# The largest key norms reach all rows by transposes on TensorE instead of by a store and a load

## The edit

`kmax_scratch`, its store and its load go, and so does the reduction of 256 numbers in each partition. For pair 0 the key maxima are written beside the query norms into `qm[:, 2:4]` and go through the same two transposes, with 4 rows where there were 2. For pairs 1 to 3 a transpose, a reduction, a copy, a transpose back and a copy are put into steps 15 to 18 of the 32 of the pair before.

```diff
-        qm = sb("qm", [P, H], F32)
-        qx = sb("qx", [P, H], F32)
+        qm = sb("qm", [P, H + 2], F32)
+        qx = sb("qx", [P, H + 2], F32)
         kmx = sb("kmx", [P, 2], F32)
-        every_k = fall[:].rearrange("p t k h -> p (t k h)")[:, 0 : 2 * P].rearrange("p (q k) -> p q k", k=2)
...
                 load_v(0)
                 stack_keys(0)
-                spread_key_max(0)
                 for c in range(1, PAIRS):
                     load_k(c)
                     load_v(c)
                     stack_keys(c)
-                    spread_key_max(c)
...
                 def turn_norms(part):
-                    heads = slice(0, 2) if part == 0 else slice(2, H)
-                    count = heads.stop - heads.start
+                    cols = slice(0, 4) if part == 0 else slice(4, H + 2)
+                    count = cols.stop - cols.start
+                    if part == 0:
+                        pe.wait_ge(k_max, 1)
...
+                def turn_key_norms(c):
+                    pe.wait_ge(k_max, c + 1)
+                    nc.tensor.transpose(psM[0][0:2, 0:P], kmx[:], ident[:]).then_inc(km_turned, 1)
+
+                def turn_key_norms_back(c):
+                    pe.wait_ge(km_chain, 2 * c)
+                    nc.tensor.transpose(psM[0][:, P : P + 2], row_bc[0:2, :], ident[0:2, 0:2]).then_inc(km_turned, 1)
...
+                        if s == 15:
+                            turn_key_norms(c)
+                        if s == 17:
+                            turn_key_norms_back(c)
...
                 def key_max(c):
                     dve.wait_ge(k_norm, c * PIECES + PIECES)
-                    need(dve, kmax_out, c * 16)
-                    nc.vector.tensor_reduce(kmx[:], psK[c % 2].rearrange("p t k -> p k t"), AX_X, ALU.max).then_inc(k_max, 1)
-
-                def largest_key(c):
-                    dve.wait_ge(kmax_in, c * 16 + 16)
-                    nc.vector.tensor_reduce(kx[:, c, :], every_k.rearrange("p q k -> p k q"), AX_X, ALU.max).then_inc(kx_made, 1)
+                    nc.vector.tensor_reduce(kmx[:] if c else qm[:, 2:4], psK[c % 2].rearrange("p t k -> p k t"), AX_X, ALU.max).then_inc(k_max, 1)
+
+                def key_norms_over_rows(c):
+                    dve.wait_ge(km_turned, 2 * c - 1)
+                    nc.vector.tensor_reduce(row_top[0:2, :], psM[0][0:2, 0:P], AX_X, ALU.max).then_inc(km_chain, 1)
+                    dve.wait_ge(km_chain, 2 * c - 1)
+                    nc.vector.tensor_copy(row_bc[0:2, :], row_top[0:2, :].to_broadcast([2, P])).then_inc(km_chain, 1)
+
+                def key_norms_in_place(c):
+                    dve.wait_ge(km_turned, 2 * c)
+                    nc.vector.tensor_copy(kx[:, c, :], psM[0][:, P : P + 2]).then_inc(kx_made, 1)
...
                 most_stats()
-                largest_key(0)
                 dve.wait_ge(gat_done, MU)
                 scale_low(LAST)
...
-                        if s == 24:
-                            largest_key(c)
+                        if s == 16:
+                            key_norms_over_rows(c)
+                        if s == 18:
+                            key_norms_in_place(c)
```

More of the change, by code:

```diff
@@ L83, in gat_then_attention @@
     src_d = nc.dram_tensor("src_scratch", (H, IB), F32, kind="Internal").ap()
-    kmax_d = nc.dram_tensor("kmax_scratch", (PAIRS, P, 2), F32, kind="Internal").ap()
     xT_v = xT.rearrange("(c p) n -> p c n", p=P)
@@ L325, in gat_then_attention @@
         k_max = sem("k_max")
-        kmax_out = sem("kmax_out")
-        kmax_in = sem("kmax_in")
+        km_turned = sem("km_turned")
+        km_chain = sem("km_chain")
         kx_made = sem("kx_made")
@@ L471, in stack_keys @@
                                 sp.dma_start(kT[c % 2][to, e, cols], part[rows, cols]).then_inc(kT_in, 16)
[L473 to L480, removed]
                 def load_w(later):
@@ L619, in key_norms @@
                     need(pe, k_max, c - 1)
+                    if c > 1:
+                        pe.wait_ge(kx_made, c - 1)
                     for t in range(PT):
@@ L645, in turn_norms @@
                         pe.wait_ge(qT_ready, 1)
-                    nc.tensor.transpose(psM[part][0:count, 0:P], qm[:, heads], ident[:]).then_inc(qm_turned, 1)
+                    nc.tensor.transpose(psM[part][0:count, 0:P], qm[:, cols], ident[:]).then_inc(qm_turned, 1)
                 def turn_norms_back(part):
-                    count = 2 if part == 0 else H - 2
+                    count = 4 if part == 0 else H - 2
                     pe.wait_ge(qn_chain, 4 * part + 3)
                     nc.tensor.transpose(psM[part][:, P : P + count], row_bc[0:count, :], ident[0:count, 0:count]).then_inc(qm_turned, 1)
+                def turn_key_norms(c):
[4 more added lines that the diff above has]
+                    nc.tensor.transpose(psM[0][:, P : P + 2], row_bc[0:2, :], ident[0:2, 0:2]).then_inc(km_turned, 1)
                 def scores(G):
@@ L1105, in key_max @@
                     dve.wait_ge(k_norm, c * PIECES + PIECES)
-                    need(dve, kmax_out, c * 16)
-                    nc.vector.tensor_reduce(kmx[:], psK[c % 2].rearrange("p t k -> p k t"), AX_X, ALU.max).then_inc(k_max, 1)
-                def largest_key(c):
-                    dve.wait_ge(kmax_in, c * 16 + 16)
-                    nc.vector.tensor_reduce(kx[:, c, :], every_k.rearrange("p q k -> p k q"), AX_X, ALU.max).then_inc(kx_made, 1)
+                    nc.vector.tensor_reduce(kmx[:] if c else qm[:, 2:4], psK[c % 2].rearrange("p t k -> p k t"), AX_X, ALU.max).then_inc(k_max, 1)
[7 more added lines that the diff above has]
+                    nc.vector.tensor_copy(kx[:, c, :], psM[0][:, P : P + 2]).then_inc(kx_made, 1)
                 def bound(c):
-                    dve.wait_ge(kx_made, c + 1)
+                    need(dve, kx_made, c)
                     dve.wait_ge(qn_chain, 4 if c == 0 else 8)
                     need(dve, shift_ready, c)
-                    nc.vector.tensor_tensor(qk[:], qx[:, 2 * c : 2 * c + 2], kx[:, c, :], ALU.mult).then_inc(qk_made, 1)
+                    nc.vector.tensor_tensor(
+                        qk[:], qx[:, 2 * c + 2 : 2 * c + 4] if c else qx[:, 0:2], kx[:, c, :] if c else qx[:, 2:4], ALU.mult
+                    ).then_inc(qk_made, 1)
                 def shift_out(c):
@@ L1164, in largest_norms @@
                 def largest_norms(part):
-                    heads, count = (slice(0, 2), 2) if part == 0 else (slice(2, H), H - 2)
+                    heads = slice(2, H) if part else slice(0, 2)
                     of = (first_squares, squares)[part]
@@ L1169, in largest_norms @@
                     dve.wait_ge(q_norms, part + 1)
-                    nc.vector.tensor_reduce(qm[:, heads], qn2[:, :, heads].rearrange("p s h -> p h s"), AX_X, ALU.max).then_inc(qn_chain, 1)
+                    nc.vector.tensor_reduce(qm[:, 4:] if part else qm[:, 0:2], qn2[:, :, heads].rearrange("p s h -> p h s"), AX_X, ALU.max).then_inc(qn_chain, 1)
                 def norms_over_rows(part):
-                    count = 2 if part == 0 else H - 2
+                    count = 4 if part == 0 else H - 2
                     dve.wait_ge(qm_turned, 2 * part + 1)
@@ L1179, in norms_in_place @@
                 def norms_in_place(part):
-                    heads, count = (slice(0, 2), 2) if part == 0 else (slice(2, H), H - 2)
+                    cols, count = (slice(0, 4), 4) if part == 0 else (slice(4, H + 2), H - 2)
                     dve.wait_ge(qm_turned, 2 * part + 2)
-                    nc.vector.tensor_copy(qx[:, heads], psM[part][:, P : P + count]).then_inc(qn_chain, 1)
+                    nc.vector.tensor_copy(qx[:, cols], psM[part][:, P : P + count]).then_inc(qn_chain, 1)
                 def masked(G):
```

## What the kernel has to compute

```python
# layer 0
hp  = einsum('nd,hdf->hnf', x, W)
e   = leaky_relu(f_src[:, :, None] + f_dst[:, None, :], 0.2)
att = softmax(where(adj > 0, e, NEG_FILL))
x   = layernorm(x + elu(concat_heads(att @ hp)))
# layer 1
q, k, vv = heads(x) * 64**-0.5, heads(x2), heads(v)
att = softmax(where(adj > 0, q @ k^T, NEG_FILL))
x   = layernorm(x + concat_heads(att @ vv))
```

## The kernel as it stood

| | |
|---|---|
| time, median of 3 runs | 567.34 us (567.07 to 567.68) |
| time of the profiled execution | 565.32 us |
| its span (slowest core, core 2) | 563.7 us |
| spans of the 8 cores | 558.4 to 563.7 us |
| busy: PE / DVE / ACT | 489.1 / 491.7 / 403.2 us |
| chain that ended last: PE / DVE / ACT / issue / DMA | 61 / 11 / 9 / 8 / 7% |
| of it, load of `fall<-kmax_scratch` | 2% |
| of it, store of `kmax_scratch<-kmx` | 1% |

### Its profile

One profiled execution on the slowest core, in us unless ns is written; L12 is line 12 of the kernel. 1 busy time (PEld: TensorE's weight loads), 2 busy tenths in 40 slices (PEclk: granted clock), 3 DMA queues, 4 the chain that ended last, 5 costly groups with the idle time before them and its releaser, 6 DMA issues.

```text
span 563.7 us, 20820 instructions; the slowest of 8 cores (558.4 to 563.7 us)
## 1 busy us (share of the span) xinstructions
PE 489.1 (87%) x8700; PEld 387.7 (69%) x8700; DVE 491.7 (87%) x599; ACT 403.2 (72%) x507; POOL 48.3 (9%) x46
## 2 busy tenths in 40 slices
PE   1799889999999998777059899999999999999991
PEld 1699879999999998766044565666656665656551
DVE  2574999999999998999178999889997999899996
ACT  2576779888877879899029786698767986666650
POOL 2000000000000000000010014110510114120200
PEclk9979999999999999889559899999999999999997
DMA  7978644000000230029210564602492062000002
GB/s 198 317 246 253 203 172 97 5 22 22 4 23 4 91 84 23 2 83 220 89 71 1 151 150 136 174 3 58 95 247 64 1 151 11 3 1 1 2 1 76
DMA packets 33275, 50.11 MB, mean 89 GB/s; under 512 B 1944, under 2 KB 19864, under 8 KB 32672
## 3 DMA queue, kind: packets, MB, share of 16 engines
q1 hardware_dynamic: 33184, 48.79, 31.7%
HBM read 39.33 MB, written 1.07 MB: 72 GB/s over the span
## 4 chain that ended last, share of the span: by engine, by line
PE 61%; DVE 11%; ACT 9%; issue 8%; DMA 7%; SPq 3%; DVEq 0%; ACTq 0%; POOLq 0%; POOL 0%
PE bank L608 14%; PE bank L586 12%; PE bank L676 9%; PE bank L694 9%; PE bank L669 6%; PE bank L680 5%; PE bank L698 4%; DMA mask_space<-in_xT 4%; DVE mask_space L1195 3%; ACT mask_space L822 3%; ACT mask_space L891 2%; SPq L471 2%; DMA fall<-kmax_scratch 2%; DVE mask_space L1188 1%; DMA kmax_scratch<-kmx 1%
## 5 line engine op out<-in xcount | busy, mean ns | idle before, releaser
L891 ACT ACTIVATE mask_space<-bank,shift 128x1024 f32<-128x1024 f32 x128 | 142.5, 1118 | 58.7 <-PE bank L680 44.6
L1195 DVE TENSOR_TENSOR mask_space<-mask_space 128x1024 f16<-128x1024 f32 x128 | 153.1, 1231 | 16.6 <-ACT mask_space L891 11.8
L608 PE MATMUL bank<-mask_space 128*128 128x65 f16 x4096 | 138.2, 195 | 17.8 <-DVE mask_space L1039 6.6
L608 PEld LDWEIGHTS bank<-mask_space 128*128 128x128 fp8e4 x4096 | 134.1, 98 | 20.0 <-issue 19.9
L822 ACT ACTIVATE mask_space<-src_space,dst_up 128x512 fp8e4<-128x512 f32 x200 | 126.2, 707 | 0.0
L694 PE MATMUL bank<-x_hi_space,mask_space 128*128 128x129 f16 x1024 | 106.6, 221 | 6.7 <-DVE mask_space L1195 6.1
L694 PEld LDWEIGHTS bank<-x_hi_space,mask_space 128*128 128x128 bf16 x1024 | 92.0, 98 | 29.2 <-issue 17.8
L698 PE MATMUL bank<-x_hi_space,mask_space 128*128 128x65 f16 x1024 | 103.2, 193 | 0.0
L698 PEld LDWEIGHTS bank<-x_hi_space,mask_space 128*128 128x128 f16 x1024 | 90.7, 98 | 11.7 <-issue 0.3
L586 PE MATMUL bank<-w_space,x_hi_space 128*128 128x128 f16 (+1 forms) x1024 | 93.4, 224 | 3.9 <-DVE w_space L1217 1.6
L586 PE MATMUL bank<-w_space,x_lo_space 128*128 128x128 f16 (+1 forms) x512 | 91.4, 223 | 0.0
(11 more groups left out here) (121 smaller groups left out, 473.8 us busy)
## 6 DMA issues: line engine op xcount, KB each, us to landing
mask_space<-in_xT SPq DMA_DIRECT2D x8, 1024.0 KB, 13.3
hp_space<-in_x2T SPq DMA_DIRECT2D x4, 2048.0 KB, 13.0
hp_space<-in_v SPq DMA_DIRECT2D x4, 2048.0 KB, 15.0
adj_space<-in_adjT SPq DMA_DIRECT2D x5, 1024.0 KB, 5.5
x_lo_space<-x_lo_space SPq DMA_DIRECT2D x16, 256.0 KB, 5.6
mask_space<-x_lo_space SPq DMA_DIRECT2D x16, 256.0 KB, 4.9
X<-in_adjT SPq DMA_DIRECT2D x3, 1024.0 KB, 6.8
src_space<-src_scratch SPq DMA_DIRECT2D x8, 256.0 KB, 4.3
```

The costliest lines, as they stand in the source:

```text
L608: last = nc.tensor.matmul(psU[h % 2][:, k, r * F1 : (r + 1) * F1], mask[k][:, n % MASKS, t * IB + r * P : t * IB + (r + 1) * P], uw[:, n / ...
L891: act.activation(E[:, G % RING, :], psS[G % 2], ACT.Exp, bias=shift[:, h : h + 1], scale=SCALE).then_inc(e_ready, 1)
L1195: nc.vector.tensor_tensor(plo[:, G % RING, :], E[:, G % RING, :], Ehi[:, G % RING, :], ALU.subtract).then_inc(plo_done, 1)
```

## On the chip

The edit hardly moved the run time (-0.49%).

The changed kernel takes 563.94 us (median of 21 executions, 560.04 to 574.68) beside 567.07 us of the kernel before in the same measurement. The ratio is 0.9951, with a 95% interval of 0.9932 to 0.9970: faster by about 2.8 us, less than half of the forecast 7.3, and outside the range of 556.5 to 563.0. A second measurement gave 562.91 beside 566.93 us, ratio 0.9935 (0.9914 to 0.9956).

The account below looks back on a forecast made before the run. The prediction took the slowest core's chain of waits through the key maxima's store and load as the bound, layer 1 by TensorE and VectorE together: 8.5 us off less 1.2 us gives -7.3 us, 560.0 us, range 556.5 to 563.0.

Parts of the forecast that it names:

- forecast 7.3: Whole kernel: 8.5 us off the maximum before costs, less 1.2 us charged in layer 1, giving -7.3 us.
- What sets the end there: Where the layers meet: without the transfers `scale_low` waits for the last gather alone, 10.6 us earlier on core 2.
- The last gathers keep their time: End of TensorE's last gather taken as 270.0 us, so `scale_low` starts at about 270.1 on core 2.
- strongest way to a slower kernel: Last gathers: SyncE's 2 MB load, issued 8 us earlier, stretches "issue" waits by 8.5 us; time 568.5 us.
- Layer 1 costs 1.2 us: Layer 1: added transposes and VectorE operations charged 0.4 us for each of three pairs; pair 0 costs nothing.
- The slowest core: Maximum over cores: core 0's gain of 7.9 us plus 0.6 us by which core 2 was behind it, 8.5 us.
- A higher clock after a shorter idle: TensorE after the idle before the warm-up products: shorter idle may leave its clock higher; counted as nothing.

## Afterwards

### Why the prediction was wrong

- **What sets the end there: right.** The prediction said that VectorE stood idle for the load of the key maxima ahead of the last head, and that about 10.6 us on one core and 7.9 us on another would go. The wait of the last head's first operation behind TensorE's last gather fell from 9.35 to 0.31 us in the mean of the 8 cores. With the store and the load left in and only the reduction of the loaded maxima moved behind the last head on VectorE, the kernel was 6.6 us faster (ratio 0.9884, 0.9851 to 0.9917). The two transfers cost only through the place of that reduction in VectorE's order.
- **The last gathers keep their time: the step that failed.** The sum took the end of the last gather from the trace of before. The change also moves SyncE's 2 MB load of the next keys to where TensorE is still gathering. From the key maxima to the last gather the cores took 15.5 us in place of 13.5, on four of eight over 17. With the load held back until the last gather it was 13.4 us, and a dead 4 MB copy in its place made a TensorE wait of 12.1 us. On the long cores the packet with TensorE's next instructions began 7.0 to 8.1 us after the load was issued, on all others at most 2.7 us after it. That delay is worth some 2.5 us on a core that is hit; the rest of its 3 to 4 us is a wait whose packet had begun before the load. The prediction had this as its strongest way to a slower kernel, as a stretch of 8.5 us; it came at 3 to 4 us on some cores and was priced at nothing in the sum.
- **Layer 1 costs 1.2 us: mis-sized.** It cost 2.1 us: the heads in which pairs 1 to 3 are prepared grew by 0.6 to 0.8 us each, the last by 0.5, and the first shrank by 0.5. With these pairs left on the store and the load, layer 1 fell from 268.9 to 266.7 us (before: 266.8). The prediction weighed the three added VectorE operations against the one removed. But the removed one (0.4 us) stood at a step where it did not show, as VectorE waited 0.57 us for ScalarE a few operations on (0.77 us without it), and the added ones (0.27 + 0.21 + 0.15 us) stand where VectorE has no idle time. A product of keys beside them also took 1.67 us where it had taken 1.22; why is not shown.
- **The slowest core: too favourable.** The prediction took the gain of the core with the least to gain in one execution, and otherwise the cores' order of that execution. In 11 executions of the kernel before the slowest core was 3.0 us above the mean core (565.1 and 562.2 us), in 6 of the changed kernel beside them 4.6 us (561.5 and 556.9). So the mean core gained 5.3 us and the slowest 3.7. Part of this is the stretched gathers, which hit single cores. Part is that a core whose gathers ended late lost less by waiting (read from the traces; no run tests it alone): in the profile before, the gathers ended over 6.2 us from the first core to the last, and what followed started over 4.1 us. Without the wait every lateness goes through. With only VectorE's order changed the slowest core was still 4.4 us above the mean, and 2.5 us in the kernel before beside it. With the change made for the first pair alone and the load held back, so that both costs above were gone, the mean core gained 7.7 us and the slowest 5.8.
- **The cause of the outcome**, then: 9.0 us of waiting removed in the mean, less 2.1 us of work placed where VectorE is full, less 1 to 2 us of longer gathers (0.6 to 1.3 us of it by the load that the change sets free, an estimate from 2.5 us on two and on four of eight cores), and less some 2 us because the slowest core is further from the mean. Of 9.0 that leaves 3 to 4; the two measurements say 2.8 and 3.7. The 1.1 to 1.5 us by which the changed kernel's traces came later to the key maxima are not in this sum, as it is not known whether they belong to the change.
- **A higher clock after a shorter idle: rightly counted as nothing.** From the last head's first operation to the first exponent the cores took 14.9 us before and 15.1 us after, though TensorE's idle time ahead of the warm-up products had fallen from 13.9 to 16.8 us to 6.4 us.
- **Still open.** Why one core took 17.5 us for these gathers in the kernel in which only VectorE's order was changed, where the large load comes later; on it three waits marked "issue" (1.35, 3.23 and 1.69 us) fell into these gathers, on the others of that kernel one or two. And why the last head grew by 0.5 us, although no work was added to it: it took 44.5 to 44.6 us in the four kernels with the added transposes and 44.1 to 44.3 in the four without. And why the cores came to the key maxima about 1 us later in the first four than in the other four.

The Trainium skill, "Runtime: NRT & Kernel Launch", section "Instruction fetch mechanics", says that an engine's instructions are refilled over a DMA queue of its own in 16 KiB blocks of 256 instructions, at a cost "mostly hidden". The traces agree with the blocks: the queue marked "instruction" moved 1.15 MB in 70 packets, 16.4 KB each, and the two waits marked "issue" lie 126 products and as many weight loads apart. That the cost is hidden they do not bear out here: on core 6 after, such packets started at 266.5 and 275.3 us and the gathers went on at 269.3 and 277.8, behind waits of 2.8 and 3.3 us.

### What to carry to other kernels

Before replacing a slow transfer, look whether its consumer must stand where it stands: moving one 0.4 us reduction behind work that did not need it gained more (6.6 us) than removing the transfer did (2.8 to 3.7). A wait of SyncE is also a brake on everything it issues later, so ask what a removed one lets go, and whether a fully unrolled TensorE stream is running then. Added small operations (0.6 us for each pair) cost all of their time here, at steps where the engine had none idle, and for a time set by the slowest of 8 cores a gain read from one execution should be cut by how much the removed wait evened the cores out.

### What the runs showed of the hardware that was not expected

Here a data load delayed an engine that does not use it. TensorE's wait ahead of the last 32 gathers was 0.9 to 2.5 us on the cores of the kernel before, 2.8 to 4.2 us on those that the early 2 MB load hit, and 7.5 and 12.1 us with 4 MB on two cores, while four cores of the same execution stayed at 1.7 to 2.0. The length of this wait alone does not mark a hit core: it was 3.1 us on one core where the large load came only after the gathers. That it goes through the instruction packets is read from their times; that traffic makes the wait is shown by the dead copy. A packet that began within 2.7 us of the load's issue came in time (17 cores, 11.3 to 15.4 us from the key maxima to the last gather); on the 7 hit cores none began between then and 7.0 to 8.1 us after the issue (17.2 to 18.4 us).

The clock fell too, but that added nothing to the delay. On core 6 after, 126 gathers took 5.23 us behind a wait of 2.81 us, and 4.10 us on core 3 behind one of 0.38. The stretch of core 6 shows a granted clock of 0.79 (the columns are us, the busy time and instructions of PE, PEld, DVE, ACT and POOL, the granted clock, the DMA engines' busy share and GB/s):

```profile
270.00:274.60 4.60, 4.55 (x117) 4.42 (x114) 3.63 (x6) 4.12 (x2) 0.00 (x0) 0.79 1.06 295
```

A granted clock below 1 is a mean over the stretch of its two levels, 2.4 and 1.2 GHz, so part of this stretch ran at the lower one. But the slower gathers only ate up the wait for the next packet. Core 2 in the second trace of the changed kernel was hit as well, its gathers ran in 4.09 us, and its wait was longer instead:

```profile
265.31 4.09 PE L595 MATMUL bank<-mask_space 128*128 128x65 f16 x126 [2.44 <-issue]
273.57 1.28 PE L595 MATMUL bank<-mask_space 128*128 128x65 f16 x32 [4.17 <-issue]
```

Gathers and wait together are 8.26 us there and 8.52 us on core 6. The lower clock showed only in the last 32 gathers of some cores: 1.92 us on core 5 after, at a granted clock of 0.50, and 1.16 us on core 3, at 1.00.
